# Summing h and h² for the layer norm: pair additions on VectorE and three TensorE rounds in place of four

## The chip, the core and the metric

The kernel runs on one core of a Trainium2 chip. The metric is the device time of one execution in microseconds; of several executions the median is given. The core's engines work from queues of their own and wait for each other through semaphores: TensorE (PE; its weight loads are shown apart as PEld), VectorE (DVE), ScalarE (ACT), GpSimd (POOL) and SyncE (SP, which issues the transfers here).

## What is computed

The reference is a stack of two gated cross-attentions and two feed-forward layers over `x` of 128 x 128 x 256. The change lies in the last of them alone:

```python
h = jnp.einsum('btd,hd->bth', x, absmean(W_fc))        # x: layer norm of the residual; h has 1024 features
h = jax.nn.gelu(h, approximate=False)
h = layernorm(h, ln_w, ln_b)                           # mean and variance over the 1024 features
return jnp.einsum('bth,dh->btd', h, absmean(W_proj))
x = x + jnp.tanh(g_ffn[1]) * _L1_ffn_ref(_layernorm(x, axis=-1), ...)
```

`absmean` makes the weights ternary. The layer norm over the 1024 features needs, for each token, the sum of h and the sum of h².

## The kernel before

The last stage is `ternary_ffn` (L1723 and after). It works through 32 quads `q`, a quad being four of the 128 rows of the batch, 512 tokens. Features lie on the partitions: the 1024 features of `h` are FC = 8 chunks `f` of 128 partitions x 512 tokens. The layer norm is not applied to `h`: the projection runs on the Gelu's output times `ln_w`, and mean and deviation come in at the end, as factors `ca` and `cb` of each token.

Every engine has a program written out by hand, in the order in which it is listed, with the loop of `steps` over the quads; `first` and `last` mark the quads at the ends. A step `f` of a quad is:

- TensorE: `hidden` (L1788, four bf16 matmuls into one of two PSUM banks `hb`), then `back` (L1800, eight bf16 matmuls into the output banks) for the chunk LAG = 3 earlier, which for f below 3 belongs to the quad before. `hidden` of chunk 0 waits for both low parts of its quad's input (`tl`). After f = 1 comes the second half sum of the quad before, after f = 3 `sums` (L1821), after f = 5 the first half sum of this quad, and after f = 4 and 6 `turn` (L1777), the transposes of the next quad's normalised input, both into one bank, so that the second waits for the first's low part.
- ScalarE, `chunk`: Gelu into `hf[:, f]` in fp32 (L1861), times `ln_w` as bf16 into `hT` (L1865), square into `hq[:, f]` (L1867). `high` (L1853) copies a transposed bank as bf16 ahead of chunks 5 and 7; `sum_out` (L1873) copies the finished sums to SBUF after chunk 1.
- VectorE, `chunk` (L1969): what bf16 lost of `h` times `ln_w`, as a second bf16 part. `low_part` (L1965): the same for the input. Around the chunks lie `stats` of the next quad (L1946, L1952) at f = 1, `normalise` (L1959) at f = 3, `moments` of the quad before (L1974 to L1980) at f = 4, and its output: `add` (L1984, L1986; the factors, and the waits for `back` and for the transfer of the quad before that) and `add_rows` for rows 0 and 1 at f = 5 and for rows 2 and 3 at f = 7 (L1995 and L1999, one each per row), both ahead of the low part of the same step.
- GpSimd: `deviation` (L1893, L1897) for the next quad's input, `deviation2` (L1902, L1906) for `h`, and `finish` (L1911), which adds a constant to each of the four output rows. SP then issues the quad's output transfer (L1934).

**The half sums** (`half_sum`, L1805 to L1816). Sums over features are sums over partitions, so they are matmuls with a stationary tile of ones, 32 columns wide, in fp32. The PSUM bank `sbank` is taken as four strips of 32 partitions, to which different matmuls can go at a time. The strips 0 and 1 take chunks of `hf`, the strips 2 and 3 chunks of `hq`. A round is one matmul in each of the four strips; 16 streams (8 of `hf`, 8 of `hq`) make four rounds, two per half sum. `sums` adds the strips up, through `share`, which holds 1/32 for partitions 0 to 63 in one column and for 64 to 127 in the other.

At the start of the stage GpSimd fills `share` with three memsets, and TensorE waits for them; VectorE does `stats(0)` and then waits for GpSimd's `deviation(0)`.

Of the kernel before, what the change touches and what calls it, by code (L numbers as in the profile page):

```python
# [49 lines left out]
def first(b, k):  # L50

    return isinstance(b, int) and b < k
# [1670 lines left out]
def ternary_ffn(nc, ctx, K):  # L1723
# [12 lines left out]
    def sb(name, shape, dt=F32):  # L1736
        return ctx.enter_context(nc.sbuf_tensor("h_" + name, shape, dt))

    def sem(name):
        return new_signal(nc, K, "h_" + name)  # L1740
# [9 lines left out]
    hT = sb("hT", [P, RH, 2, G], BF16)  # L1750
    s12 = sb("s12", [P, G])
    share = sb("share", [P, 2])
    m12, msq, var, ve2, rs2 = sb("m12", [P, 2 * SC]), sb("msq", [P, SC]), sb("var", [P, SC]), sb("ve2", [P, SC]), sb("rs2", [P, SC])
    ca, cb = sb("ca", [P, SC]), sb("cb", [P, SC])
    osb = sb("osb", [P, SC, D])
    tbank, sbank, hb, yb = banks[0], banks[1], banks[2:4], banks[4:8]
    (bns, mvs, ves, rss, xhs, tmm, th, tl, hmm, hfs, hqs, hh, hl, used, halves, s12s, sum_mm, m12s, msqs, vars_,
     ve2s, rs2s, cas, cbs, o1, o2, o3, stored, shares) = (sem(x) for x in (
        "bn", "mv", "ve", "rs", "xhat", "t_mm", "t_high", "t_low", "h_mm", "h", "h_square", "h_high", "h_low",
        "h_used", "h_half_summed", "h_sums", "sum_mm", "means", "mean_square", "variance", "ve2", "rs2",  # L1760
        "ca", "cb", "out1", "out2", "out3", "stored", "share"))
    outv = K.out.rearrange("(q s) p d -> q p s d", s=SC)

    def y_of(p, s):
# [3 lines left out]
    with nc.Block() as block:  # L1768

        @block.tensor  # L1770
        def _(pe):
            def turn(q, c):
                pe.wait_ge(xhs, q + 1)
                if c or not first(q, 1):
                    pe.wait_ge(tl, DC * q + c)
                for s in range(SC):
                    mm = pe.transpose(tbank[:, s * P:(s + 1) * P], xh[:, s, c * P:(c + 1) * P], K.ident[:, :])  # L1777
                mm.then_inc(tmm, 1)

            def hidden(q, p, f):  # L1780
                if f == 0:
                    pe.wait_ge(tl, DC * (q + 1))
                if f >= 2 or not first(q, 1):
                    pe.wait_ge(hfs, q * FC + f - 1)
                k = 0
                for part in range(2):
                    for c in range(DC):
                        mm = pe.matmul(hb[f % 2][:, :], wf[:, c, f * P:(f + 1) * P], xT[:, p, part, c, :],  # L1788
                                       start=k == 0, stop=k == 3)
                        k += 1  # L1790
                mm.then_inc(hmm, 1)

            def back(q, p, f):
                pe.wait_ge(hl, q * FC + f + 1)
                if f == 0 and not first(q, 2):
                    pe.wait_ge(o1, SC * (q - 1))

                for s in range(SC):
                    for part in range(2):
                        mm = pe.matmul(y_of(p, s), hT[:, f % RH, part, s * P:(s + 1) * P], wp[:, f, :],  # L1800
                                       start=f == 0 and part == 0 and s % 2 == 0,
                                       stop=f == FC - 1 and part == 1 and s % 2 == 1)
                mm.then_inc(used, 1)

            def half_sum(q, r):  # L1805

                pe.wait_ge(hqs, q * FC + (r + 1) * HALF)
                if r == 0 and not first(q, 1):
                    pe.wait_ge(m12s, q)
                for i in range(0, HALF, 2):  # L1810
                    for k, src in enumerate((hf, hq)):
                        for j in range(2):
                            at = 64 * k + 32 * j
                            mm = pe.matmul(sbank[at:at + 32, :], K.ones[:, 0:32], src[:, r * HALF + i + j, :],  # L1814
                                           start=r == 0 and i == 0, stop=r == 1 and i == HALF - 2)
                mm.then_inc(halves, 1)  # L1816

            def sums(q, p):
                pe.wait_ge(s12s, q + 1)
                for s in range(SC):  # L1820
                    mm = pe.matmul(sbank[:, 2 * s:2 * s + 2], s12[:, s * P:(s + 1) * P], share[:, :], start=True, stop=True)  # L1821
                mm.then_inc(sum_mm, 1)

            pe.wait_ge(shares, 3)
            turn(0, 0)
            turn(0, 1)
            for q, p, h in steps(pe, nq):
                for f in range(FC):
                    hidden(q, p, f)
                    if f >= LAG:  # L1830
                        back(q, p, f - LAG)
                    elif not first(q, 1):
                        back(q - 1, 1 - p, f + FC - LAG)
                    if f == 1 and not first(q, 1):
                        half_sum(q - 1, 1)
                    if f == 3 and not first(q, 1):
                        sums(q - 1, 1 - p)
                    if f == 5:
                        half_sum(q, 0)
                    if f in (4, 6) and not last(q, nq, 1):  # L1840
                        turn(q + 1, (f - 4) // 2)
            for f in range(FC - LAG, FC):
                back(nq - 1, 1, f)
            half_sum(nq - 1, 1)
            sums(nq - 1, 1)

        @block.scalar
        def _(act):
            def high(q, p, c):
                act.wait_ge(tmm, DC * q + c + 1)  # L1850
                if c == 0 and not first(q, 2):
                    act.wait_ge(hmm, (q - 1) * FC)
                act.activation(xT[:, p, 0, c, :], tbank[:, :], ACT.Copy).then_inc(th, 1)  # L1853

            def chunk(q, f):
                act.wait_ge(hmm, q * FC + f + 1)
                if not first(q, 1):
                    act.wait_ge(hl, (q - 1) * FC + f + 1)
                    if f % HALF == 0:
                        act.wait_ge(halves, 2 * (q - 1) + f // HALF + 1)  # L1860
                act.activation(hf[:, f, :], hb[f % 2][:, :], ACT.Gelu).then_inc(hfs, 1)  # L1861
                act.wait_ge(hfs, q * FC + f + 1)
                if f >= RH or not first(q, 1):
                    act.wait_ge(used, q * FC + f - RH + 1)
                act.activation(hT[:, f % RH, 0, :], hf[:, f, :], ACT.Copy, scale=lnw[:, f:f + 1]  # L1865
                               ).then_inc(hh, 1)
                act.activation(hq[:, f, :], hf[:, f, :], ACT.Square).then_inc(hqs, 1)  # L1867

            def sum_out(q):
                act.wait_ge(halves, 2 * q + 2)  # L1870
                if not first(q, 1):
                    act.wait_ge(sum_mm, q)
                act.activation(s12[:, :], sbank[:, :], ACT.Copy).then_inc(s12s, 1)  # L1873

            high(0, 0, 0)
            high(0, 0, 1)
            for q, p, h in steps(act, nq):
                for f in range(FC):
                    if f in (5, 7) and not last(q, nq, 1):
                        high(q + 1, 1 - p, (f - 5) // 2)  # L1880
                    chunk(q, f)
                    if f == 1 and not first(q, 1):
                        sum_out(q - 1)
            sum_out(nq - 1)

        @block.gpsimd
        def _(pool):
# [22 lines left out]
                    pool.wait_ge(o2, SC * q + s + 1)  # L1910
                    pool.tensor_tensor(osb[:, s, :], osb[:, s, :], gu2[:, :], ALU.add).then_inc(o3, 1)  # L1911

            pool.memset(share[:, :], 0.0).then_inc(shares, 1)
            pool.wait_ge(shares, 1)
            pool.memset(share[0:64, 0:1], 1.0 / 32).then_inc(shares, 1)
            pool.memset(share[64:P, 1:2], 1.0 / 32).then_inc(shares, 1)
            pool.wait_ge(shares, 3)
            deviation(0)
            for q, p, h in steps(pool, nq):
                if not last(q, nq, 1):  # L1920
# [18 lines left out]
        def _(dve):  # L1939
# [27 lines left out]
            def chunk(q, f):  # L1967
                dve.wait_ge(hh, q * FC + f + 1)
                dve.scalar_tensor_tensor(hT[:, f % RH, 1, :], hf[:, f, :], lnw[:, f:f + 1],  # L1969
                                         hT[:, f % RH, 0, :], ALU.mult, ALU.subtract).then_inc(hl, 1)  # L1970

            def moments(q):
                dve.wait_ge(sum_mm, q + 1)
                dve.tensor_scalar(m12[:, :].rearrange("p (k s) -> p k s", k=2),  # L1974
# [25 lines left out]
                                             ALU.mult, ALU.add).then_inc(o2, 1)  # L2000

            stats(0)
            normalise(0)
            low_part(0, 0, 0)
            low_part(0, 0, 1)
            for q, p, h in steps(dve, nq):
                for f in range(FC):
# [3 lines left out]
                        normalise(q + 1)  # L2011
                    if f == 4 and not first(q, 1):
                        moments(q - 1)
                    if f == 5 and not first(q, 1):
                        add(q - 1)
                        add_rows(q - 1, 1 - p, (0, 1))
                    if f == 7 and not first(q, 1):
                        add_rows(q - 1, 1 - p, (2, 3))
                    if f in (5, 7) and not last(q, nq, 1):
                        low_part(q + 1, 1 - p, (f - 5) // 2)  # L2020
                    chunk(q, f)
            moments(nq - 1)
            add(nq - 1)
            add_rows(nq - 1, 1, range(SC))
# [106 lines left out]
```

## Time and profile before

| | |
|---|---|
| median of 3 runs | 4103.44 us (4101.91 to 4105.87) |
| the profiled execution | 4104.81 us, of which its span is 4103.2 us |
| TensorE clock granted, mean over the span | 0.962 of full speed |
| busy share of the span | PE 90%, PEld 61%, DVE 62%, ACT 56%, POOL 42% |
| last stage | from about 3403 us to the end, 32 quads |
| output transfers | 32 of 512 KB, issued by SP |

The profile shows one execution. A busy engine is not an engine at its peak: matmuls are pipelined, and a matmul's listed duration reaches past the start of the next, so the cost of a matmul in a stream is the distance between two starts. The idle time of an engine is put down to what released it. A line such as L1814 is the line of the kernel that issued the instruction.

### The profile page before, as it was taken

What the parts mean: (1) busy time and instruction counts of PE and PEld (TensorE: products, weight loads), DVE (VectorE), ACT (ScalarE), POOL (GpSimd) and SP (SyncE); (2) the same over time, 40 slices, a digit from 0 to 9 for tenths busy, and PEclk for the clock granted to TensorE, in tenths of its full rate; (3) what the DMA queues carried; (4) which work ended last, traced back from release to release, by engine and by line L of the source; (5) the groups of instructions that cost most, each with busy time, mean ns of one, the idle gap of its engine ahead of it and who ended that gap; (6) DMA issues with size and microseconds to landing.
All of it is one profiled execution on the core that took longest, in us unless ns stands there. A gap on an engine that the chain in (4) does not pass through costs nothing. (4 is left out here: it accounts for less than half of the span.)

```text
span 4103.2 us, 90936 instructions
## 1 busy us (share of the span) xinstructions
PE 3694.9 (90%) x25376; PEld 2508.4 (61%) x25556; DVE 2530.6 (62%) x6213; ACT 2314.1 (56%) x7623; POOL 1705.1 (42%) x2108
## 2 busy tenths in 40 slices
PE   7999999999999999710999999998899798999998
PEld 4666666666666666410666666665566695555554
DVE  5888888888888888730333333333777335666665
ACT  4777777777777777445222222222454236777776
POOL 3555555555555555366011111100677631333333
PEclk9999999999999999855999999999999899999999
DMA  1111111111111111033111111111333351000000
GB/s 51 37 36 38 38 38 38 38 38 38 37 36 37 38 38 38 11 119 106 67 67 66 66 66 66 56 46 42 99 107 105 101 150 31 26 26 26 20 26 31
DMA packets 177818, 219.88 MB, mean 54 GB/s; under 512 B 25321, under 2 KB 144876, under 8 KB 177772
## 3 DMA queue, kind: packets, MB, share of 16 engines
q1 hardware_dynamic: 155916, 150.11, 12.0%
q0 software_dynamic: 16096, 48.25, 3.9%
q10 hardware_dynamic: 5760, 20.97, 1.3%
q8 instruction: 21, 0.34, 0.0%
q14 instruction: 25, 0.20, 0.0%
HBM read 143.62 MB, written 75.63 MB: 53 GB/s over the span
## 5 line engine op out<-in xcount | busy, mean ns | idle before, releaser
L525 ACT ACTIVATE a_pr<-a_bank,a_negm 128x128 f32<-128x128 f32 x2048 | 734.4, 393 | 334.5 <-PE a_bank L433 328.0
L344 POOL TENSOR_TENSOR a_km<-a_kT,a_headmask 128x1024 f32<-128x1024 f32 x256 | 596.4, 2351 | 201.8 <-DVE a_kT L645 201.8
L425 PE MATMUL a_bank<-a_km,a_qT 128*128 128x512 f32 x1024 | 578.9, 647 | 0.0
L1218 DVE SCALAR_TENSOR_TENSOR d_hT<-d_hb,d_hT 128x512 bf16<-128x512 f32 x320 | 219.0, 691 | 552.2 <-ACT d_hT L1188 552.2
L1188 ACT ACTIVATE d_hT<-d_hb 128x512 bf16<-128x512 f32 x320 | 190.4, 597 | 557.7 <-PE d_hb L1139 556.3
L1139 PE MATMUL d_hb<-d_tT,d_w 128*128 128x512 bf16 x1820 | 446.7, 380 | 39.9 <-DVE d_hT L1218 31.6
L525 ACT ACTIVATION_READ_ACCUMULATOR a_pr<-a_bank,a_negm 128x1 f32 x2048 | 475.6, 232 | 0.0
L1151 PE MATMUL d_yb<-d_w,d_hT 128*128 128x256 bf16 x3840 | 458.4, 273 | 0.0
L631 DVE TENSOR_REDUCE a_negm<-a_bank 128x4 f32<-128x512 f32 x512 | 351.9, 687 | 164.8 <-PE a_bank L425 84.2
L1151 PEld LDWEIGHTS d_yb<-d_w,d_hT 128*128 128x128 bf16 x3840 | 375.7, 98 | 94.7
L636 DVE TENSOR_TENSOR a_pT<-a_bank,a_pT 128x512 bf16<-128x512 f32 x512 | 350.6, 685 | 8.7 <-ACT a_pT L549 1.3
L1969 DVE SCALAR_TENSOR_TENSOR h_hT<-h_hf,h_lnw,h_hT 128x512 bf16<-128x512 f32 x256 | 192.5, 752 | 226.4 <-ACT h_hT L1865 226.4
L549 ACT ACTIVATE a_pT<-a_bank 128x512 bf16<-128x512 f32 x512 | 328.5, 642 | 0.4 <-PE a_bank L433 0.4
L433 PE MATMUL a_bank<-ident,a_pr 128*128 128x128 f32 x2048 | 325.4, 282 | 0.0
L1139 PEld LDWEIGHTS d_hb<-d_tT,d_w 128*128 128x128 bf16 x1920 | 184.9, 98 | 220.8 <-DVE d_hT L1218 51.2
L1788 PE MATMUL h_bank<-h_xT,h_wf 128*128 128x512 bf16 x945 | 249.6, 381 | 55.7 <-DVE h_xT L1965 48.9
L1112 POOL CAST d_w<-d_staging 128x2048 bf16<-128x2048 f32 x14 | 26.4, 1885 | 602.3 <-PE d_yb L1151 559.7
L1800 PE MATMUL h_bank<-h_wp,h_hT 128*128 128x256 bf16 x2048 | 265.1, 273 | 0.6 <-DVE h_hT L1969 0.6
L1800 PEld LDWEIGHTS h_bank<-h_wp,h_hT 128*128 128x128 bf16 x2048 | 200.3, 98 | 78.0 <-DVE h_hT L1969 0.9
L1356 POOL DMA_INDIRECT e_eo<-eout,e_at x128 | 128.3, 1002 | 269.0 <-DVE e_at L1443 234.0
L351 POOL TENSOR_SCALAR a_ve<-a_mv 128x1 f32<-128x1 f32 x128 | 24.5, 192 | 515.7 <-DVE a_mv L683 515.7
L1861 ACT ACTIVATE h_hf<-h_bank 128x512 f32<-128x512 f32 x256 | 150.8, 589 | 130.2 <-PE h_bank L1788 117.5
(272 smaller groups left out, 7980.5 us busy)
## 6 DMA issues: line engine op xcount, KB each, us to landing
d_rows<-disp SPq DMA_DIRECT2D x41, 512.0 KB, 3.2
disp<-a_zeros SPq DMA_DIRECT2D x128, 160.0 KB
eout<-d_ys ACTq DMA_DIRECT2D x40, 512.0 KB, 2.6
a_xin<-x SPq DMA_DIRECT2D x128, 128.0 KB
a_cin<-ctx SPq DMA_DIRECT2D x128, 128.0 KB
e_cin<-ctx SPq DMA_DIRECT2D x128, 128.0 KB
g_cin<-ctx SPq DMA_DIRECT2D x128, 128.0 KB, 2.3
out<-h_osb SPq DMA_DIRECT2D x32, 512.0 KB, 2.9
```

The lines of the kernel that those rows point to most:

```text
L344: pool.tensor_tensor(km[:, p, c * HC:(c + 1) * HC, :], kT[:, c, :].unsqueeze(1).broadcast_to([P, HC, P]), headmask[:, :, :], ALU.mult).the ...
L425: pe.matmul(sbank[u % 2][:, :], qT[:, p, c, :], km[:, p, u * UNIT:(u + 1) * UNIT, :], start=False, stop=True).then_inc(smm, 1)
L433: mm = pe.transpose(tbank[u % 2][:, j * P:(j + 1) * P], pr[:, u % 2, j, :], K.ident[:, :])
L525: ex = act.activation(pr[:, u % 2, j, :], sbank[u % 2][:, j * P:(j + 1) * P], ACT.Exp, bias=negm[:, u % 2, j:j + 1], accum_out=den[:, p, u ...
L549: act.activation(pT[:, u % 2, 0, :, :].rearrange("p a k -> p (a k)"), tbank[u % 2][:, :], ACT.Copy).then_inc(pTa, 1)
L631: dve.tensor_reduce(negm[:, u % 2, :], sbank[u % 2][:, :].rearrange("p (a k) -> p a k", k=P), AX.X, ALU.max, negate=True).then_inc(negs, 1)
L636: dve.tensor_tensor(pT[:, u % 2, 1, :, :].rearrange("p a k -> p (a k)"), tbank[u % 2][:, :], pT[:, u % 2, 0, :, :].rearrange("p a k -> p ( ...
L1139: mm = pe.matmul(bank[:, 0:G], w1[:, ep, wp, c * FF + f * P:c * FF + (f + 1) * P], tT[:, tp, c, :], start=k == 0, stop=k == 5)
L1151: mm = pe.matmul(yb[s][:, 0:D], hT[:, f % RING, hp, s * P:(s + 1) * P], w2[:, ep, wp, f * D:(f + 1) * D], start=f == 0 and hp == 0 and wp ...
L1218: dve.scalar_tensor_tensor(hT[:, f % RING, 1, :], hb[f % 2][:, 0:G], 0.0, hT[:, f % RING, 0, :], ALU.max, ALU.subtract).then_inc(hl, 1)
L1788: mm = pe.matmul(hb[f % 2][:, :], wf[:, c, f * P:(f + 1) * P], xT[:, p, part, c, :], start=k == 0, stop=k == 3)
L1800: mm = pe.matmul(y_of(p, s), hT[:, f % RH, part, s * P:(s + 1) * P], wp[:, f, :], start=f == 0 and part == 0 and s % 2 == 0, stop=f == FC ...
```

## The change

`hf` chunks are added in pairs on VectorE, in place: chunk 2i becomes chunk 2i plus chunk 2i + 1, after both have been squared and cast. That leaves 4 streams of `hf` and 8 of `hq`, 12 in three rounds: one round in the first half sum (two pairs, two squares), two in the second. Any strip now can take either kind: the stationary tile `pick[:, k]` has ones in its first 16 columns for `hf` (k = 0) and in its last 16 for `hq` (k = 1), zeros elsewhere. `share` then has to separate 16 partitions from 16; it is made from a pattern that TensorE transposes and VectorE copies. On VectorE the output rows 0 and 1 move from f = 5 to behind chunk 6, rows 2 and 3 from f = 7, ahead of the low part, to behind chunk 7 and its pair addition; `add` moves from f = 5 to f = 6.

```diff
+    pick = sb("pick", [P, 2, 32])
+    pattern = sb("pattern", [P, P])
...
             def half_sum(q, r):
 
-                pe.wait_ge(hqs, q * FC + (r + 1) * HALF)
-                if r == 0 and not first(q, 1):
-                    pe.wait_ge(m12s, q)
-                for i in range(0, HALF, 2):
-                    for k, src in enumerate((hf, hq)):
-                        for j in range(2):
-                            at = 64 * k + 32 * j
-                            mm = pe.matmul(sbank[at:at + 32, :], K.ones[:, 0:32], src[:, r * HALF + i + j, :],
-                                           start=r == 0 and i == 0, stop=r == 1 and i == HALF - 2)
+                pe.wait_ge(hps, q * HALF + 2 * r + 2)
+                if r == 0:
+                    pe.wait_ge(hqs, q * FC + 2)
+                    if not first(q, 1):
+                        pe.wait_ge(m12s, q)
+                    streams = (((0, 0),), ((0, 2),), ((1, 0),), ((1, 1),))
+                else:
+                    pe.wait_ge(hqs, (q + 1) * FC)
+                    streams = (((0, 4), (1, 4)), ((0, 6), (1, 5)), ((1, 2), (1, 6)), ((1, 3), (1, 7)))
+                for turn_ in range(len(streams[0])):
+                    for strip in range(4):
+                        k, f = streams[strip][turn_]
+                        mm = pe.matmul(sbank[32 * strip:32 * strip + 32, :], pick[:, k, :], (hf, hq)[k][:, f, :],
+                                       start=r == 0, stop=r == 1 and turn_ == 1)
                 mm.then_inc(halves, 1)
...
-            pe.wait_ge(shares, 3)
+            pe.wait_ge(shares, 8)
+            pe.transpose(sbank[:, 0:P], pattern[:, :], K.ident[:, :]).then_inc(patterned, 1)
+            pe.wait_ge(shares, 10)
             turn(0, 0)
...
                 if not first(q, 1):
                     act.wait_ge(hl, (q - 1) * FC + f + 1)
-                    if f % HALF == 0:
-                        act.wait_ge(halves, 2 * (q - 1) + f // HALF + 1)
+                    if f in (0, 2):
+                        act.wait_ge(halves, 2 * (q - 1) + f // 2 + 1)
...
-            pool.memset(share[:, :], 0.0).then_inc(shares, 1)
-            pool.wait_ge(shares, 1)
-            pool.memset(share[0:64, 0:1], 1.0 / 32).then_inc(shares, 1)
-            pool.memset(share[64:P, 1:2], 1.0 / 32).then_inc(shares, 1)
-            pool.wait_ge(shares, 3)
+            pool.memset(pick[:, :, :], 0.0).then_inc(shares, 1)
+            pool.memset(pattern[:, :], 0.0).then_inc(shares, 1)
+            pool.wait_ge(shares, 2)
+            for k in range(2):
+                pool.memset(pick[:, k, 16 * k:16 * k + 16], 1.0).then_inc(shares, 1)
+            for i in range(4):
+                pool.memset(pattern[:, 32 * i:32 * i + 16], 1.0 / 16).then_inc(shares, 1)
+            pool.wait_ge(shares, 8)
             deviation(0)
...
+            def pair_rows(q, i):
+                dve.wait_ge(hqs, q * FC + 2 * i + 2)
+                dve.tensor_tensor(hf[:, 2 * i, :], hf[:, 2 * i, :], hf[:, 2 * i + 1, :], ALU.add).then_inc(hps, 1)
+
...
             stats(0)
+            dve.wait_ge(patterned, 1)
+            dve.tensor_copy(share[:, 0:1], sbank[:, 0:1]).then_inc(shares, 1)
+            dve.tensor_scalar(share[:, 1:2], sbank[:, 0:1], -1.0, 1.0 / 16, ALU.mult, ALU.add).then_inc(shares, 1)
             normalise(0)
...
                     if f == 4 and not first(q, 1):
                         moments(q - 1)
-                    if f == 5 and not first(q, 1):
-                        add(q - 1)
-                        add_rows(q - 1, 1 - p, (0, 1))
-                    if f == 7 and not first(q, 1):
-                        add_rows(q - 1, 1 - p, (2, 3))
                     if f in (5, 7) and not last(q, nq, 1):
                         low_part(q + 1, 1 - p, (f - 5) // 2)
+                    if f == 6 and not first(q, 1):
+                        add(q - 1)
                     chunk(q, f)
+                    if f % 2:
+                        pair_rows(q, f // 2)
+                    if f in (6, 7) and not first(q, 1):
+                        add_rows(q - 1, 1 - p, (2 * (f - 6), 2 * (f - 6) + 1))
```

## Rows read from the trace of the kernel before

**Rows 1.** One quad as a stretch: busy us and instructions per engine, granted clock, DMA share.
```profile
3685.10:3706.20 21.10, 19.46 (x142) 11.67 (x144) 13.75 (x36) 15.83 (x27) 7.06 (x9) 1.00 0.07 25
```

**Rows 2.** Groups by line, 3350 to 4103 us: busy us, mean ns, idle before, releasers.
```profile
L1788 PE MATMUL h_bank<-h_xT,h_wf 128*128 128x512 bf16 x945 | 249.6, 381 | 55.7 <-DVE h_xT L1965 48.9 <-issue 4.0 <-DVE h_hT L1969 1.1
```

**Rows 3.** Timeline around a first half sum: start us, duration us, engine, line.
```profile
3697.69 0.58 ACT L1853 ACTIVATE h_xT<-h_bank 128x512 bf16<-128x512 f32 x1
...
3697.96 0.22 DVE L1984 TENSOR_SCALAR h_ca<-h_rs,gates 128x4 f32<-128x4 f32 x1
...
3698.78 0.72 ACT L1865 ACTIVATE h_hT<-h_hf,h_lnw 128x512 bf16<-128x512 f32 x1
3698.85 0.11 PEld L1814 LDWEIGHTS h_bank<-h_hf,ones 128*32 128x32 f32 x2 [0.21 <-issue]
3698.85 0.62 PE L1814 MATMUL h_bank<-h_hf,ones 128*32 128x512 f32 x2
...
3699.30 0.60 PE L1814 MATMUL h_bank<-h_hf,ones 128*32 128x512 f32 x2
...
3699.73 0.60 PE L1814 MATMUL h_bank<-h_hf,ones 128*32 128x512 f32 x2
...
3700.70 1.04 PE L1788 MATMUL h_bank<-h_xT,h_wf 128*128 128x512 bf16 x4
```

**Rows 4.** Timeline from chunk 6 of that quad to chunk 3 of the next.
```profile
3703.16 0.75 DVE L1969 SCALAR_TENSOR_TENSOR h_hT<-h_hf,h_lnw,h_hT 128x512 bf16<-128x512 f32 x1 [1.65 <-ACT h_hT L1865]
...
3703.56 0.58 ACT L1853 ACTIVATE h_xT<-h_bank 128x512 bf16<-128x512 f32 x1
...
3703.83 0.87 DVE L1995 SCALAR_TENSOR_TENSOR h_osb<-h_bank,h_ca,xres 128x256 f32<-128x256 f32 x2
...
3705.17 2.16 POOL L1911 TENSOR_TENSOR h_osb<-h_osb,h_gu 128x256 f32<-128x256 f32 x2 [3.08 <-DVE h_osb L1999]
...
3705.41 0.68 DVE L1965 TENSOR_TENSOR h_xT<-h_bank,h_xT 128x512 bf16<-128x512 f32 x1
3706.01 0.74 DVE L1969 SCALAR_TENSOR_TENSOR h_hT<-h_hf,h_lnw,h_hT 128x512 bf16<-128x512 f32 x1
...
3706.46 0.81 PE L1788 MATMUL h_bank<-h_xT,h_wf 128*128 128x512 bf16 x3 [1.67 <-DVE h_xT L1965]
...
3707.51 0.37 SPq L1934 DMA_DIRECT2D out<-h_osb  x1
...
3708.95 0.75 DVE L1969 SCALAR_TENSOR_TENSOR h_hT<-h_hf,h_lnw,h_hT 128x512 bf16<-128x512 f32 x1 [2.20 <-ACT h_hT L1865]
...
3712.23 1.02 POOL L1897 TENSOR_TENSOR h_rs<-h_ve,half 128x4 f32<-128x4 f32 x1 [0.16 <-POOL h_ve L1893]
...
3714.28 0.75 DVE L1969 SCALAR_TENSOR_TENSOR h_hT<-h_hf,h_lnw,h_hT 128x512 bf16<-128x512 f32 x1 [2.27 <-ACT h_hT L1865]
...
3714.95 1.38 DVE L1959 TENSOR_SCALAR h_xh<-xres,h_mv,h_rs 128x256 f32 x4
```

**Rows 5.** Two lines over the span: duration ns min/median/max, first and last start.
```profile
L1969 DVE SCALAR_TENSOR_TENSOR h_hT<-h_hf,h_lnw,h_hT x256: 718/751/1217, 3417.5 to 4085.1; 128x512 bf16<-128x512 f32 x128
...
L1999 DVE SCALAR_TENSOR_TENSOR h_osb<-h_u,h_cb,h_osb x128: 473/477/946, 3445.7 to 4096.9; 128x256 f32<-128x256 f32 x128
```

**Rows 6.** DMA issues of the last stage: KB each, median us to landing.
```profile
out<-h_osb SPq DMA_DIRECT2D x32, 512.0 KB, 2.9
```

**Rows 7.** Timeline of the start of the stage.
```profile
3404.19 0.10 POOL L1913 MEMSET h_share<- 128x2 f32 x1 [87.53 <-POOLq L101]
...
3407.60 1.38 DVE L1959 TENSOR_SCALAR h_xh<-xres,h_mv,h_rs 128x256 f32<-128x256 f32 x4 [1.54 <-POOL h_rs L1897]
...
3409.13 1.09 PE L1777 MATMUL h_bank<-ident,h_xh 128*128 128x128 f32 x4 [6.55 <-DVE h_xh L1959]
```

**Rows 8.** Timeline of the tail.
```profile
4084.84 2.03 POOL L1911 TENSOR_TENSOR h_osb<-h_osb,h_gu 128x256 f32<-128x256 f32 x2 [2.87 <-DVE h_osb L1999]
...
4093.66 1.66 DVE L1995 SCALAR_TENSOR_TENSOR h_osb<-h_bank,h_ca,xres 128x256 f32<-128x256 f32 x4
```

More of the change, by code:

```diff
@@ L1757, in ternary_ffn @@
     (bns, mvs, ves, rss, xhs, tmm, th, tl, hmm, hfs, hqs, hh, hl, used, halves, s12s, sum_mm, m12s, msqs, vars_,
-     ve2s, rs2s, cas, cbs, o1, o2, o3, stored, shares) = (sem(x) for x in (
+     ve2s, rs2s, cas, cbs, o1, o2, o3, stored, shares, hps, patterned) = (sem(x) for x in (
         "bn", "mv", "ve", "rs", "xhat", "t_mm", "t_high", "t_low", "h_mm", "h", "h_square", "h_high", "h_low",
         "h_used", "h_half_summed", "h_sums", "sum_mm", "means", "mean_square", "variance", "ve2", "rs2",
-        "ca", "cb", "out1", "out2", "out3", "stored", "share"))
+        "ca", "cb", "out1", "out2", "out3", "stored", "share", "h_paired", "pattern"))
     outv = K.out.rearrange("(q s) p d -> q p s d", s=SC)
```

## The prediction

> **What bounds the kernel now.** I read the page's busy shares first, then one group of four rows of the batch ("quad") of the last stage as a stretch, the groups by line, the timeline of that quad, and the start and tail of the stage. In one quad, 21.10 us long, TensorE is busy for 19.46 us, ScalarE for 15.83, VectorE for 13.75 and GpSimd for 7.06, at a granted clock of 1.00 [rows 1]. Quads follow each other 32 times, so the stage is a TensorE loop with one hole. The groups by line put the hole at L1788, the hidden matmuls: 55.7 us idle, 48.9 of them released by VectorE's L1965, the low part of the next quad's input [rows 2]: 1.5 us per quad.
>
> The timeline shows the loop's only long chain off TensorE. Hidden chunk 6 starts at 3700.70, behind the first half sum [rows 3]. Its Gelu and bf16 copy follow on ScalarE; the copy releases VectorE's chunk 6 at 3703.16; two output rows follow from 3703.83; then the low part, 3705.41 to 3706.09; TensorE resumes at 3706.46 after 1.67 idle [rows 4]. The transposed bank had been copied out by 3704.14 (3703.56 plus 0.58), so the output rows delay the low part by 1.27. From the resumption to the next hidden chunk 6 TensorE works through.
>
> **Rounds.** Before, each half sum has two rounds of four strips, each round in two passes. Passes start at 3698.85, 3699.30 and 3699.73, a fourth follows, and the next hidden matmul starts at 3700.70 [rows 3]: 1.85 in all, of which 0.45 to the second pass, 0.43 for each of the next two, 0.54 to leave. Afterwards the first half sum has one round, the second still two. A lone round costs 0.45 + 0.54 = 0.99, so 0.86 goes. From both sides: half of 1.85 is 0.93; if the lone round's end showed its matmul's 0.62 instead of 0.54, 0.78 would go. I take 0.86, since the inner passes repeat at 0.43. It lies on the path in every quad, just ahead of hidden chunk 6: 32 x 0.86 = 27.5 us (25.0 to 29.8). Entering and leaving the strips stays twice a quad.
>
> **Pair additions.** Four 128x512 fp32 additions per quad, both inputs in SBUF. The trace has none. Nearest is L1969, same size, two SBUF inputs: 718/751/1217 ns [rows 5]. The upper end is its 1.22, the lower 0.48, the median of L1999 with half the columns [rows 5]. I take 0.75. VectorE's quad becomes 13.75 + 3.0 = 16.8 of 20.2: not full, so only the places matter. The Trainium skill, VectorE: DVE Perf Modes (section on the TRN2 errata), gives (N+151)/0.96 ns for such an addition, 691 ns as an estimate for N = 512; the sum would be the same.
>
> Each addition waits for ScalarE's square, which starts with VectorE's own chunk and is shorter, so the wait is met; behind it queue the next chunk and, once, the low part.
> - Pair 2 (f = 5). With the output rows gone from here, low part 0 can start when its bank is copied out (3697.69 plus 0.58) and `add` moves behind. Chunk 5 waits for its copy (3698.78 plus 0.72) and ends at 3700.3; pair 2 ends by 3701.0; the two small `add` operations (0.42, formerly from 3697.96) by 3701.4. Chunk 6 is wanted at 3703.16 - 0.86 = 3702.3 [rows 3, 4]. Slack 0.9; at 1.22 still 0.4.
> - Pair 1 (f = 3) follows the normalisation (3714.95 plus 1.38) and chunk 3, so it ends by 3717.8. The half sum that now waits for it, with hidden chunk 6 queued behind, came at 3698.85, so 21.10 later, 3719.95. Slack 2.1.
> - Pair 3 (f = 7) follows chunk 7, which ends at 3706.75, while GpSimd's output additions run until 3707.33 [rows 4]; held by them it ends by 3708.1. The second half sum comes two hidden and two output steps after the resumption, near 3709.9: slack 1.8.
> - Pair 0 (f = 1) falls into VectorE's idle 2.27 ahead of chunk 2 [rows 4].
>
> **Order on VectorE.** Output rows 2 and 3 (1.58, now from 3703.83 to 3705.41) move behind pair 3, so chunk 0 moves from 3708.95 to 3709.7, or 3710.2 if a GpSimd addition holds it. Statistics, chunk 1 and GpSimd's power move by at most 1.2: the power ends at 3714.45 instead of 3713.25, and the normalisation that needs it is at 3714.95 [rows 4]. Covered by 0.5; if not, normalisation, then the transposes, would be late next. The output transfer, issued at 3707.51, moves some 4 us; with 2.9 us to landing [rows 6] it is home by 3714.5, some five ahead of the next `add`, near 3719. SP queues nothing else; GpSimd's next deviation waits for the statistics anyway.
>
> At f = 7 the low part is now written ahead of output rows 2 and 3, but rows 0 and 1 now stand between chunk 6 and that low part. The chain is again chunk, two rows, low part: **the 1.67 stays**, only 0.86 earlier. ScalarE's wait for the second half sum moves from chunk 4 to chunk 2; its copy of the sums, just ahead of chunk 2, waits for the same half sum already: nothing.
>
> **Start.** Five more GpSimd memsets (0.10 for the one shown; at 0.25 they would end by 3406), one transpose (four take 1.09 there) and two small VectorE operations end by about 3407; VectorE waits until 3407.60 for the first power, and the transposes until 3409.13 [rows 7]. Nothing; a microsecond once if that cover failed.
>
> **Tail.** The last half sum waits for pair 3, which GpSimd's additions, until 4086.87, may hold some 0.2 too long; then rows 2 and 3 of quad 30, their additions and transfer end near 4093.5, about when VectorE starts quad 31's outputs, 4093.66 [rows 8]. I put +0.5 (0 to 1.2).
>
> **Sum.** 4104.81 - 27.5 + 0.5 = 4077.8 against the profiled execution, which lies 1.4 above the median of the runs, 4103.44; so 4076.4.
>
> **Rivals.**
> - *GpSimd blocks VectorE on the chain.* L1969 takes 1.217 at its worst, in the tail beside a GpSimd addition, 0.751 otherwise [rows 5, 8]. One such hit per quad between chunk 6 and the low part gives back 0.47 x 31 = 14.6: 4091. Against it: the same order, rows then low part, shows no such delay now (low part 0.68 and chunk 7 0.74 beside GpSimd's 2.16 [rows 4]); the new additions meet GpSimd only behind chunk 7. The Trainium skill, SBUF — State Buffer (Who interferes with whom), says that a VectorE instruction with two SBUF inputs and a GpSimd one that reads SBUF block each other fully, and that issue order decides; the tail's 1.217 agrees, and by that rule pair 3 is held.
> - *The boundary wait goes too.* If the low part ran ahead of all output rows, 1.27 x 31 = 39 us more: 4037. The program order speaks against it.
> - *Nothing comes back.* If VectorE, not TensorE, released chunk 6, the 0.86 would become waiting. That needs pair 2 to end 0.9 + 0.86 late, an addition of 2.5 us: 4104.
> - *Slower: mixed strips don't overlap.* Two of the three rounds now hold different stationary columns in different strips, where all strips held the same ones. If only strips with equal columns ran side by side, a mixed round would cost 1.72: two of them add 1.72, the saved round takes off 0.86, +27.5 in all, 4131. It decides from a mixed round of 1.29. Against it: each strip gets a load of its own already, the first two at 3698.85, and different moving tiles run together [rows 3]. Equal contents can't show more.
>
> **How the numbers follow.** Forecast 0.86; GpSimd on the chain 0.04 (4091, still faster); boundary wait 0.03; nothing 0.04; slower 0.03. About 0.2%, 8 us, is what a measurement of this kernel can tell from no change. Faster 0.93, same 0.04, slower 0.03. The range: 29.8 saved gives 4074; 25.0 saved, 0.7 more in the tail and 1 at the start give 4081; the runs shown spread by 2 to either side: 4071 to 4083. It leaves out only the rivals.
>
> **What would show it.** Right: the first half sum takes 1.0; quads are 20.2 apart; L1788's idle time on the low part stays near 1.5 a quad; the additions take 0.7, the one behind chunk 7 or the chunk 0 after it near 1.2; VectorE's chunk 6 is still released by ScalarE. Wrong: passes of a mixed round 0.86 apart; TensorE idle ahead of a half sum, released by VectorE; a boundary wait that grew or vanished; normalisation released by GpSimd, and transposes late.

## The result and the profile after

The changed kernel takes 4076.4 us (median of 4 runs, 4075.21 to 4079.73), the kernel before on the same chip 4103.88 (4 runs): a ratio of 0.9932, with a 95% interval of 0.9919 to 0.9944, 27.5 us less. The profiled execution took 4079.73 us, 3.3 above the median, with a span of 4078.1. Its last stage starts 1.7 later than before, at 3405.90 instead of 3404.19 [rows 7], behind stages that the change leaves alone; from there to the end of the span it takes 672.2 us instead of 699.0: 26.8 less.

One quad of the changed kernel as a stretch, from one `sum_out` to the next (length, then busy us and instructions of PE, PEld, VectorE, ScalarE and GpSimd, granted clock, DMA share, GB/s). It answers to [rows 1]:

```profile
3681.62:3701.88 20.26, 18.82 (x137) 11.42 (x136) 16.63 (x40) 15.83 (x28) 8.45 (x8) 1.00 0.08 26
```

0.84 less time and four more VectorE instructions. (TensorE's busy time differs by only 0.64 because two records of matmuls are missing in the stretch before: at two places three of four `hidden` matmuls are listed.) By the starts of its weight loads, averaged over 30 quads, every step of TensorE's loop is the same before and after to 0.01 us, but for the first half sum, which goes from 1.85 to 1.00. The groups by line of the last stage, from 3350 us on (busy us, mean ns, idle before and its releasers), answer to [rows 2] and [rows 5]:

```profile
L1790 PE MATMUL h_bank<-h_xT,h_wf 128*128 128x512 bf16 x1024 | 264.9, 382 | 45.3 <-DVE h_xT L1977 45.1
L1981 DVE SCALAR_TENSOR_TENSOR h_hT<-h_hf,h_lnw,h_hT 128x512 bf16<-128x512 f32 x256 | 205.1, 801 | 112.8 <-ACT h_hT L1874 112.6
L1920 POOL TENSOR_TENSOR h_osb<-h_osb,h_gu 128x256 f32<-128x256 f32 x128 | 151.9, 1207 | 197.0 <-DVE h_osb L2015 197.0
L1986 DVE TENSOR_TENSOR h_hf<-h_hf 128x512 f32<-128x512 f32 x128 | 88.1, 688 | 0.0
```

Lines have moved: `hidden` is L1790, the low part L1977, VectorE's chunk L1981, `pair_rows` L1986, GpSimd's output addition L1920. The hole at `hidden` on the boundary from quad to quad, the boundary wait, is still there, 45.1 us on the low part or 1.46 at each of 31 boundaries. That the 48.9 of before are more is a matter of records: at about every second boundary of that trace the first of the four `hidden` matmuls is missing, as in the 1.67 of [rows 4], where the weight load already starts at 3706.23. Where all four are there, the wait before is 1.43 to 1.52, but for the last boundary:

```profile
3685.12 1.03 PE L1788 MATMUL h_bank<-h_xT,h_wf 128*128 128x512 bf16 x4 [1.43 <-DVE h_xT L1965]
...
3706.23 0.55 PEld L1788 LDWEIGHTS h_bank<-h_xT,h_wf 128*128 128x128 bf16 x4 [1.73 <-issue]
```

The 128 additions take 0.688 us each, 2.75 a quad.

The timeline of that quad, from the first half sum to the next quad's power (start us, duration us), answers to [rows 3] and [rows 4]:

```profile
3689.78 0.62 PE L1821 MATMUL h_bank<-h_hf,h_pick 128*32 128x512 f32 x2
3689.80 0.62 PE L1821 MATMUL h_bank<-h_hq,h_pick 128*32 128x512 f32 x2
...
3690.24 0.60 PE L1821 MATMUL h_bank<-h_hf,h_pick 128*32 128x512 f32 x2
...
3690.78 1.04 PE L1790 MATMUL h_bank<-h_xT,h_wf 128*128 128x512 bf16 x4
3691.14 0.69 DVE L1986 TENSOR_TENSOR h_hf<-h_hf 128x512 f32<-128x512 f32 x1
...
3693.24 0.75 DVE L1981 SCALAR_TENSOR_TENSOR h_hT<-h_hf,h_lnw,h_hT 128x512 bf16<-128x512 f32 x1 [1.07 <-ACT h_hT L1874]
...
3693.91 0.87 DVE L2011 SCALAR_TENSOR_TENSOR h_osb<-h_bank,h_ca,xres 128x256 f32<-128x256 f32 x2
...
3695.25 2.77 POOL L1920 TENSOR_TENSOR h_osb<-h_osb,h_gu 128x256 f32<-128x256 f32 x2 [5.40 <-DVE h_osb L2015]
...
3695.49 0.68 DVE L1977 TENSOR_TENSOR h_xT<-h_bank,h_xT 128x512 bf16<-128x512 f32 x1
3696.09 0.74 DVE L1981 SCALAR_TENSOR_TENSOR h_hT<-h_hf,h_lnw,h_hT 128x512 bf16<-128x512 f32 x1
...
3696.31 1.03 PE L1790 MATMUL h_bank<-h_xT,h_wf 128*128 128x512 bf16 x4 [1.45 <-DVE h_xT L1977]
3696.74 0.68 DVE L1986 TENSOR_TENSOR h_hf<-h_hf 128x512 f32<-128x512 f32 x1
...
3698.69 2.06 POOL L1920 TENSOR_TENSOR h_osb<-h_osb,h_gu 128x256 f32<-128x256 f32 x2 [0.67 <-DVE h_osb L2015]
...
3699.03 1.12 DVE L1981 SCALAR_TENSOR_TENSOR h_hT<-h_hf,h_lnw,h_hT 128x512 bf16<-128x512 f32 x1
...
3702.68 1.26 POOL L1906 TENSOR_TENSOR h_rs<-h_ve,half 128x4 f32<-128x4 f32 x1 [0.16 <-POOL h_ve L1902]
...
3705.08 1.38 DVE L1971 TENSOR_SCALAR h_xh<-xres,h_mv,h_rs 128x256 f32 x4
```

The lone mixed round enters at 3689.78, its second pass starts 0.46 later, and the next hidden matmul follows at 3690.78: 1.00 instead of 1.85. The strips with `hf` and those with `hq` start within 0.02 of each other. Chunk 6 (3693.24) is still released by ScalarE, after 1.07 of VectorE's idle time, and the chain of chunk, two rows and low part is the old one. Beside and behind the low part, GpSimd's first two additions last 2.77 instead of 2.16 [rows 4], and chunk 0 lasts 1.12 instead of 0.75.

Start and tail of the stage, for [rows 7] and [rows 8]:

```profile
3405.90 0.15 POOL L1922 MEMSET h_pick<- 128x64 f32 x1 [86.94 <-POOLq L101]
...
3410.83 1.09 PE L1779 MATMUL h_bank<-ident,h_xh 128*128 128x128 f32 x4 [3.85 <-DVE h_xh L1971]
...
4061.00 1.21 DVE L1986 TENSOR_TENSOR h_hf<-h_hf 128x512 f32<-128x512 f32 x1
...
4062.27 0.11 PEld L1821 LDWEIGHTS h_bank<-h_hf,h_pick 128*32 128x32 f32 x2 [0.36 <-DVE h_hf L1986]
```

From the first memset to the transposes 4.93 us pass, before 4.94. In the tail the last pair addition is held by GpSimd (1.21), and the last half sum waits 0.36 for it.

### The profile page after: what moved, and what is told of

It is laid out like the page before. It is cut to its first block and busy times, and to the rows that moved or that the text cites. A ratio compares the mean times of both kernels' runs of the same rounds, so it can differ in the third digit from the quotient of the medians.

```text
span 4078.1 us, 90832 instructions
## 1 busy us (share of the span) xinstructions
PE 3685.2 (90%) x25301; PEld 2500.5 (61%) x25301; DVE 2622.3 (64%) x6343; ACT 2314.7 (57%) x7623; POOL 1741.7 (43%) x2113
## 5 line engine op out<-in xcount | busy, mean ns | idle before, releaser
L1139 PE MATMUL d_hb<-d_tT,d_w 128*128 128x512 bf16 x1920 | 462.8, 381 | 34.3 <-DVE d_hT L1218 31.7
L1790 PE MATMUL h_bank<-h_xT,h_wf 128*128 128x512 bf16 x1024 | 264.9, 382 | 45.3 <-DVE h_xT L1977 45.1
L1981 DVE SCALAR_TENSOR_TENSOR h_hT<-h_hf,h_lnw,h_hT 128x512 bf16<-128x512 f32 x256 | 205.1, 801 | 112.8 <-ACT h_hT L1874 112.6
L1920 POOL TENSOR_TENSOR h_osb<-h_osb,h_gu 128x256 f32<-128x256 f32 x128 | 151.9, 1207 | 197.0 <-DVE h_osb L2015 197.0
```

Source lines behind the costliest of these rows:

```text
L1139: mm = pe.matmul(bank[:, 0:G], w1[:, ep, wp, c * FF + f * P:c * FF + (f + 1) * P], tT[:, tp, c, :], start=k == 0, stop=k == 5)
```

## The experiments

The theory is the prediction's: one round fewer on TensorE's path is the whole gain, and additions and order on VectorE are hidden. Its rivals here: the gain has another source, such as the order; the cover is so thin that GpSimd or one more addition ends it.

### The round alone

The kernel before, with the second round of the first half sum left out (so chunks 2 and 3 of h and h² are missing in the sums); nothing else is changed:

```diff
-                for i in range(0, HALF, 2):
+                for i in range(0, HALF, 2)[:1 + r]:
```

> The kernel before, with the first half sum cut to its first round (chunks 2 and 3 of h and of its square are left out of the sums); no pair additions, no new order, the old stationary ones. Theory (the gain is one round per quad, and additions, order and start cost nothing): quads 20.25 us apart, 27.5 us less than before, about 4076, the same as the changed kernel within 2 us. Rival (additions or the later output rows take part of the gain): this kernel is clearly faster than the changed one, by what they cost. Rival (the round is worth less than 0.86 and the new order gives the rest): well above 4080.

Measured: 4075.32 us (5 runs), ratio 0.9928 (0.9915 to 0.9942) against 4104.73. The round by itself gives the whole gain, 29 us; what pairs, order and start cost together is the distance to the changed kernel, 0.9928 against 0.9932, which the intervals don't tell from nothing.

### The order alone

The kernel before, with four rounds and no additions, but VectorE's new order:

```diff
-                    if f == 5 and not first(q, 1):
-                        add(q - 1)
-                        add_rows(q - 1, 1 - p, (0, 1))
-                    if f == 7 and not first(q, 1):
-                        add_rows(q - 1, 1 - p, (2, 3))
...
+                    if f == 6 and not first(q, 1):
+                        add(q - 1)
                     chunk(q, f)
+                    if f in (6, 7) and not first(q, 1):
+                        add_rows(q - 1, 1 - p, (2 * (f - 6), 2 * (f - 6) + 1))
```

> The kernel before with the new order on VectorE alone: low part 0 without output rows ahead of it, rows 0 and 1 behind chunk 6, rows 2 and 3 behind chunk 7; all four rounds, no pair additions. Theory: rows still stand between chunk 6 and the second low part, so the boundary wait stays at 1.5 us per quad and the time at 4103.9, within 3. Rival (the order helps by itself): faster by more than 8 us and a smaller boundary wait.

Measured: 4103.6 us (11 runs), ratio 0.9996 (0.9987 to 1.0005). By itself the order is worth nothing.

### How much VectorE can still take ahead of chunk 6

The changed kernel with one more addition ahead of pair 2, or three; their sums go to a tile that nothing reads:

```diff
...
                 dve.wait_ge(hqs, q * FC + 2 * i + 2)
+                for j in range(1 if i == 2 else 0):
+                    dve.tensor_tensor(junk[:, j, :], hf[:, 2 * i, :], hf[:, 2 * i + 1, :], ALU.add).then_inc(junks, 1)
```

> The changed kernel with one more addition of the same size ahead of pair 2, its result unused. Theory (VectorE is idle 1.07 us ahead of chunk 6, and an addition in a row of others costs 0.61): hidden, 4076 within 3. Rival (additions cost their time): 0.61 x 32 = 20 us more, 4096.

Measured: 4077.36 us (4 runs), ratio 0.9932 (0.9917 to 0.9947), that of the changed kernel. One more fits; of the 1.07 ahead of chunk 6, 0.48 are left, and ScalarE still releases it:

```profile
3691.74 0.75 DVE L1982 SCALAR_TENSOR_TENSOR h_hT<-h_hf,h_lnw,h_hT 128x512 bf16<-128x512 f32 x1 [0.48 <-ACT h_hT L1875]
```

With `range(3 if i == 2 else 0)`:

> The changed kernel with three more additions ahead of pair 2, results unused. Theory: 1.83 us against 1.07 of idle time, chunk 6 is 0.76 late in every quad, the boundary wait grows to some 2.2 us, and the quads to 21.0 us where the granted clock stays full: 4100. If, as with the old order, TensorE's clock falls to half behind waits above 2 us, the quads in which it does are 2.2 us longer still and the total lands between 4110 and 4140. Rival (the chain through VectorE is not the limit): below 4085.

Measured: 4132.14 us (4 runs), ratio 1.0066 (1.0051 to 1.0082): slower than the kernel before. Its timeline at one boundary, and two neighbouring quads of the same kernel as stretches:

```profile
3691.38 0.75 DVE L1982 SCALAR_TENSOR_TENSOR h_hT<-h_hf,h_lnw,h_hT 128x512 bf16<-128x512 f32 x1 [0.30 <-DVE h_cb L2005]
...
3694.43 1.31 PE L1791 MATMUL h_bank<-h_xT,h_wf 128*128 128x512 bf16 x4 [2.45 <-DVE h_xT L1978]
```

```profile
3657.47:3678.74 21.27, 18.61 (x134) 11.40 (x136) 18.45 (x43) 15.81 (x27) 7.91 (x8) 1.00 0.07 25
3678.74:3701.68 22.94, 20.29 (x134) 12.06 (x136) 19.55 (x44) 15.94 (x28) 9.64 (x10) 0.93 0.13 45
```

Chunk 6 is now released by VectorE itself, behind `add`, and TensorE waits 2.45 instead of 1.45. That 1.0 is what separates the quads at full clock from those of the changed kernel (21.27 against 20.26). The other quads take 1.7 more at a mean granted clock of 0.93. Of the 31 quads 13 are of that kind, so 31 x 1.0 + 13 x 1.7 = 53, against 52.2 between the two profiled executions. The expected total holds, its terms less well: the wait was expected at 2.2, and a quad with the lower clock at 2.2 more. The slack ahead of chunk 6 lies between one addition and three, as the 1.07 in its row says.

### The old order with the additions

The changed kernel with VectorE's order of before; additions and three rounds stay:

```diff
+                    if f == 5 and not first(q, 1):
+                        add(q - 1)
+                        add_rows(q - 1, 1 - p, (0, 1))
+                    if f == 7 and not first(q, 1):
+                        add_rows(q - 1, 1 - p, (2, 3))
...
-                    if f == 6 and not first(q, 1):
-                        add(q - 1)
                     chunk(q, f)
...
-                    if f in (6, 7) and not first(q, 1):
-                        add_rows(q - 1, 1 - p, (2 * (f - 6), 2 * (f - 6) + 1))
```

> The changed kernel with the old order of output rows and low parts; pair additions and three rounds stay. Theory: VectorE's slack ahead of chunk 6 shrinks from 1.07 us to about 0.15 (two output rows of 1.6 lie ahead of chunk 5 again), but does not vanish: 4076 to 4079. Rival (the new order is what makes room for the additions): chunk 6 is released by VectorE itself, and the quads are 0.2 us or more longer, 4083 or above.

Measured: 4132.67 us (5 runs), ratio 1.007 (1.0056 to 1.0084): the expectation fails by over 50 us, and the rival in it, that the new order makes room for the additions, is borne out. The profiled execution is the shortest of the five, at 4124.66. Its timeline at a boundary, then three quads, then a microsecond inside the second of them as a stretch:

```profile
3708.13 2.76 POOL L1920 TENSOR_TENSOR h_osb<-h_osb,h_gu 128x256 f32<-128x256 f32 x2 [2.01 <-DVE h_osb L2015]
...
3709.62 0.68 DVE L1986 TENSOR_TENSOR h_hf<-h_hf 128x512 f32<-128x512 f32 x1
...
3710.23 1.22 DVE L1981 SCALAR_TENSOR_TENSOR h_hT<-h_hf,h_lnw,h_hT 128x512 bf16<-128x512 f32 x1
...
3713.76 1.04 PE L1790 MATMUL h_bank<-h_xT,h_wf 128*128 128x512 bf16 x4 [2.06 <-DVE h_xT L1977]
```

```profile
3698.46:3719.33 20.87, 18.81 (x137) 11.41 (x136) 16.48 (x40) 15.82 (x27) 8.42 (x9) 1.00 0.07 25
3719.33:3742.65 23.32, 20.71 (x137) 12.00 (x136) 17.46 (x41) 16.10 (x28) 9.90 (x10) 0.93 0.07 22
3895.86:3917.50 21.64, 19.03 (x137) 11.37 (x136) 16.71 (x40) 15.99 (x28) 9.04 (x9) 1.00 0.07 24
```

```profile
3737.00:3738.00 1.00, 1.00 (x7) 0.74 (x5) 0.00 (x0) 0.89 (x2) 0.12 (x1) 0.50 0.00 0
```

With rows 0 and 1 at f = 5, GpSimd adds them (from 3708.13, until 3710.89) just when pair 2 and chunk 6 are due. Chunk 6, back to back behind pair 2, takes 1.22 instead of 0.75, and it is on the chain: TensorE waits 2.06 instead of 1.45, and this quad at full clock takes 20.87, 0.61 more than in the changed kernel. In others the transposes wait too, and the boundary wait is 2.25: 21.64. Behind some of these longer waits the granted clock then falls to 0.50, the 1.2 GHz level, as in the last stretch above; such quads, 11 of 31 in this profiled execution, are over 22.5 us, and the one shown takes 1.7 more than one at full clock behind the same wait (23.32 against 21.64). By the starts of the weight loads, 30 quads are 45 us longer than in the changed kernel: 21 of them lie in the boundary wait, 6 at the transposes and 18 in the steps with the lower clock.

### The old order, with GpSimd later

The same, but GpSimd's additions of the output start once all four rows are there:

```diff
                 for s in range(SC):
-                    pool.wait_ge(o2, SC * q + s + 1)
+                    pool.wait_ge(o2, SC * q + SC)
```

> The changed kernel with the old order on VectorE, as in the third experiment, but GpSimd adds its constant only when all four output rows are there, so that it no longer works beside chunk 6. Theory (the old order lost its time because GpSimd's addition holds chunk 6, 1.22 us in place of 0.75, and the longer wait lets the clock fall): chunk 6 takes 0.75 again, the boundary wait falls from 2.1 to below 1.8, the clock stays full, quads of 20.3 to 20.5: 4078 to 4086. Rival (pair 2 and two output rows are simply too much work ahead of chunk 6): still 4120 or more, chunk 6 late without being held.

Measured: 4091.58 us (5 runs), ratio 0.9965 (0.9951 to 0.9978): slower than the expected 4078 to 4086, and far from the rival's 4120. The timeline, and one quad:

```profile
3695.20 0.23 DVE L2000 TENSOR_SCALAR h_ca<-h_rs,gates 128x4 f32<-128x4 f32 x1 [0.90 <-POOL h_rs L1915]
...
3698.14 0.42 PEld L1779 LDWEIGHTS h_bank<-ident,h_xh 128*128 128x128 f32 x4 [0.42 <-DVE h_xT L1977]
...
3699.27 0.74 DVE L1981 SCALAR_TENSOR_TENSOR h_hT<-h_hf,h_lnw,h_hT 128x512 bf16<-128x512 f32 x1
...
3702.33 1.03 PE L1790 MATMUL h_bank<-h_xT,h_wf 128*128 128x512 bf16 x4 [1.79 <-DVE h_xT L1977]
```

```profile
3686.93:3707.90 20.97, 18.84 (x134) 11.37 (x136) 16.88 (x40) 15.95 (x28) 7.33 (x9) 1.00 0.07 25
```

Chunk 6 is back at 0.74, the wait falls from 2.06 to 1.79, and the clock stays at 1.00: 41 of the 56 us come back. So GpSimd's addition was on the chain, and with its hold went the half clock. The rest is the old order itself: at f = 5 `add` (which waits 0.90 for GpSimd's power), two rows, the low part, chunk 5 and pair 2 stand in one queue, so chunk 6 starts behind pair 2 without a gap, and the transposes wait for the first low part. The expectation had left the transposes out. By the starts of TensorE's weight loads, averaged over 30 quads, the wait ahead of the transposes makes a quad 0.35 longer than in the changed kernel and the boundary 0.28, and no other step differs: 30 x 0.63 = 19, the whole of what the last stage takes more (691.2 us from its first memset, against 672.2).

### The boundary wait: output rows behind the low part

The prediction's second rival made true: the changed kernel with rows 0 and 1 moved behind the low part of f = 7, ahead of chunk 7, and rows 2 and 3 left behind pair 3:

```diff
+                    if f == 7 and not first(q, 1):
+                        add_rows(q - 1, 1 - p, (0, 1))
                     chunk(q, f)
...
-                    if f in (6, 7) and not first(q, 1):
-                        add_rows(q - 1, 1 - p, (2 * (f - 6), 2 * (f - 6) + 1))
+                    if f == 7 and not first(q, 1):
+                        add_rows(q - 1, 1 - p, (2, 3))
```

> The changed kernel with output rows 0 and 1 moved once more, from behind chunk 6 to behind the second low part (ahead of chunk 7); nothing else. Theory (these two rows are the boundary wait): the low part starts when ScalarE has copied the bank, 1.25 us earlier; about 0.35 of the 1.45 us of TensorE's wait stays, as ScalarE's chain is next; 31 x 1.1 = 34 us less than the changed kernel, about 4042. Rival (the wait is ScalarE's or TensorE's own, and VectorE is only the last named): no more than 8 us off. Rival (chunk 7 and pair 3, now behind the rows, hold up the second half sum): TensorE waits there instead, gain below 20.

Measured: 4052.24 us (4 runs), ratio 0.9872 (0.9856 to 0.9887): 24 less than the changed kernel, not 34. Timeline and groups by line:

```profile
3703.51 1.03 PE L1790 MATMUL h_bank<-h_xT,h_wf 128*128 128x512 bf16 x4 [0.28 <-DVE h_xT L1977]
...
3704.64 2.04 POOL L1920 TENSOR_TENSOR h_osb<-h_osb,h_gu 128x256 f32<-128x256 f32 x2 [5.21 <-DVE h_osb L2015]
...
3704.87 1.22 DVE L1981 SCALAR_TENSOR_TENSOR h_hT<-h_hf,h_lnw,h_hT 128x512 bf16<-128x512 f32 x1
...
3706.01 1.21 DVE L1986 TENSOR_TENSOR h_hf<-h_hf 128x512 f32<-128x512 f32 x1
...
3707.28 0.11 PEld L1821 LDWEIGHTS h_bank<-h_hf,h_pick 128*32 128x32 f32 x2 [0.40 <-DVE h_hf L1986]
```

```profile
L1790 PE MATMUL h_bank<-h_xT,h_wf 128*128 128x512 bf16 x1024 | 264.9, 382 | 8.1 <-DVE h_xT L1977 7.7
...
L1971 DVE TENSOR_SCALAR h_xh<-xres,h_mv,h_rs 128x256 f32 (+1 forms) x128 | 44.2, 409 | 11.5 <-POOL h_rs L1906 11.5
```

The boundary wait does go: 7.7 us on the low part instead of 45.1. But GpSimd now adds while chunk 7 and pair 3 run, and holds both (1.22 and 1.21); the second half sum waits for pair 3, and the normalisation, with the transposes behind it, waits for GpSimd's power. By the starts of the weight loads a quad gains 1.24 at the boundary and loses 0.20 at the second half sum and 0.18 at the transposes: the theory holds for the wait, and the second rival takes its part of the gain.

### GpSimd behind the pairs

The last experiment's kernel, with GpSimd's output additions behind pair 3:

```diff
                     if f == 7 and not first(q, 1):
+                        pool.wait_ge(hps, q * HALF + HALF)
                         finish(q - 1)
```

> The fourth experiment's kernel (output rows behind the second low part) with one wait more: GpSimd starts a quad's four additions only behind pair 3 of the next quad. Theory (with the boundary wait gone, the next limits are chunk 7 and pair 3, both held by GpSimd, which make the second half sum 0.2 late and, through chunk 0 and the statistics, the normalisation 0.2 late): chunk 7 0.75, pair 3 0.68, quads 19.1 in place of 19.45, 31 x 0.35 = 11 us less, 4041. Rival (GpSimd's own later end delays its power and so the normalisation): the normalisation waits longer for GpSimd, and the time is 4052 or above.

Measured: 4041.66 us (5 runs), ratio 0.9843 (0.983 to 0.9857), as expected: the best version, 64 us below the kernel before (4105.26 beside it) and 35 below the changed one. The timeline and a quad:

```profile
3699.07 1.03 PE L1790 MATMUL h_bank<-h_xT,h_wf 128*128 128x512 bf16 x4 [0.28 <-DVE h_xT L1978]
...
3700.43 0.74 DVE L1982 SCALAR_TENSOR_TENSOR h_hT<-h_hf,h_lnw,h_hT 128x512 bf16<-128x512 f32 x1
3701.09 0.68 DVE L1987 TENSOR_TENSOR h_hf<-h_hf 128x512 f32<-128x512 f32 x1
...
3701.94 3.62 POOL L1920 TENSOR_TENSOR h_osb<-h_osb,h_gu 128x256 f32<-128x256 f32 x4 [7.12 <-DVE h_hf L1987]
...
3703.76 1.22 DVE L1982 SCALAR_TENSOR_TENSOR h_hT<-h_hf,h_lnw,h_hT 128x512 bf16<-128x512 f32 x1
```

```profile
3704.63:3723.64 19.01, 18.61 (x134) 11.41 (x136) 17.05 (x40) 15.82 (x27) 7.05 (x9) 1.00 0.08 28
```

Chunk 7 and pair 3 run at 0.74 and 0.68, chunk 0 is held instead (1.22), which nobody misses, and TensorE is busy for 18.61 of 19.01. Both losses of the experiment before are gone from TensorE's steps, and the boundary keeps its 1.24. The normalisation still waits for GpSimd's power, the rival's sign, but nothing of TensorE's waits behind it.

### The boundary wait without the additions

The kernel before, four rounds, no additions, with that row order:

```diff
-                    if f == 5 and not first(q, 1):
+                    if f in (5, 7) and not last(q, nq, 1):
+                        low_part(q + 1, 1 - p, (f - 5) // 2)
+                    if f == 6 and not first(q, 1):
                         add(q - 1)
+                    if f == 7 and not first(q, 1):
                         add_rows(q - 1, 1 - p, (0, 1))
+                    chunk(q, f)
                     if f == 7 and not first(q, 1):
                         add_rows(q - 1, 1 - p, (2, 3))
...
-                    chunk(q, f)
```

> The kernel before (four rounds, no pair additions) with the output rows as in the fourth experiment: rows 0 and 1 behind the second low part, rows 2 and 3 behind chunk 7. Theory (the boundary wait is due to the output rows alone and stood ready to be taken without the pairs): wait falls from 1.57 to 0.3, nothing else becomes late, as VectorE has 2.7 us per quad more room than with the pairs: 31 x 1.25 = 39 us less than before, 4065. Rival (part of it is lost to GpSimd's holds as with the pairs): 31 x 0.8 = 25 less, 4079.

Measured: 4067.25 us (5 runs), ratio 0.9909 (0.9895 to 0.9922) against 4104.27. The groups by line have the boundary wait at 7.7 us instead of 48.9:

```profile
L1788 PE MATMUL h_bank<-h_xT,h_wf 128*128 128x512 bf16 x1024 | 264.9, 382 | 8.1 <-DVE h_xT L1965 7.7
```

So the boundary wait was due to the output rows alone; without it the kernel before gains 37, more than the change does, and round and row order add up: 27 + 37 = 64, which is what the version with both, and GpSimd behind the pairs, has gained.

## Why the prediction was right

The forecast was 4076.4 and the median is 4076.4; the runs spread by some 2 us, so the last digits agree by chance. The terms are what can be judged.

**The round.** Predicted 0.86 a quad; the first half sum went from 1.85 to 1.00, quads from 21.10 to 20.26, no other step of TensorE's loop changed, and the round taken out alone gives the whole gain. The slower rival, mixed strips one after the other, is out: both kinds of strip start within 0.02, and the second pass follows after 0.46, not 0.86.

**The pair additions.** Predicted 0.75, measured 0.688; behind one another they cost 0.6 from start to start, which is what one more takes off the slack. The sum doesn't change, as they are hidden. The 0.691 that the prediction worked out from the Trainium skill, VectorE: DVE Perf Modes (section on the TRN2 errata), is closer than the nearest row was. Slack ahead of chunk 6: predicted 0.9, in the trace 1.07, and bracketed by the experiments, since one more addition leaves 0.48 of it and costs nothing, and three cost 1.0 a quad.

**Who holds whom.** One step failed in its detail. Pair 3 was to be held by GpSimd and to end late; it takes 0.68 in the loop, and it is GpSimd's addition beside it that gets longer (2.77 for two). Held is chunk 0, 1.12, which the prediction had named as the other place for it. Neither is on the chain, so the sum kept its value; only in the tail is the pair addition held, as predicted. The Trainium skill, SBUF — State Buffer (Who interferes with whom), says that of a two-input VectorE instruction and a GpSimd one that reads SBUF, whichever issues first holds the other off. The traces agree in both directions. Where GpSimd's addition is already running, VectorE's 0.75 becomes 1.22. Where chunk 7 started 0.02 ahead of GpSimd's second addition and pair 3 followed without a gap, both kept their 0.74 and 0.68, and that addition took 1.91, the first one 0.91. The prediction named the issue order, but worked out a hold on VectorE only.

**The order on VectorE.** Costed at nothing, and by itself it is worth nothing. But beside the additions it is what keeps them hidden: with the old order the same additions and rounds give 4132.67. The rival "GpSimd blocks VectorE on the chain" was given 0.04, because rows and low part had shown no hold in that order; that was right for the order as written, and the rival is real one step earlier in the other order, on chunk 6: 41 of the 56 us between the two orders came back when GpSimd's additions were moved away.

**Boundary wait, start and tail.** The wait stayed: 1.46 on average. The prediction's own 1.67 and 48.9 / 31 = 1.58 read it too long, as records are missing there; by the weight loads it is the same before and after. No term of the sum hangs on its size. The rival that it goes was priced at 39; made true, it is worth 37 without the additions, and beside them 24, or 35 once GpSimd starts behind the pairs. The normalisation kept its cover: the power ends at 3703.94, 1.14 ahead of it, where 0.5 had been predicted. The start costs nothing (4.93 against 4.94). For the tail 0.5 was put: 32 x 0.86 = 27.5 less the 26.8 of the stage leaves 0.7 for the tail and all else.

## What to carry to other kernels

A round of matmuls that stands between two steps of a full TensorE loop is worth its start-to-start distance in every pass, and work moved to another engine is free only as long as the one instruction TensorE waits for still starts on time; read its idle time in the timeline and test it with one dummy instruction more. Where two engines hold each other off, place them by the chain: let the additions nobody waits for start behind the instruction on the chain, even at the price of an extra wait. And look at what stands between a releasing instruction and what it releases: the two output rows ahead of the low part cost more than the round that was saved.

## What the runs showed of the chip

TensorE's granted clock fell inside the loop in two of the kernels, the one with the old order and the one with three more additions, though TensorE is busy there for 18.81 of 20.87 us and 18.61 of 21.27 in a quad at full clock. Behind waits of 2.05 to 2.55 us at the boundary it runs at 0.50, the 1.2 GHz level, in some quads, as in the one-microsecond stretch above, and not in others. With the old order that is so in 9 of 13 quads with a wait of 2.25 to 2.27 and in 2 of 14 with one of 2.05 to 2.17; with three more additions in 13 of 28 with 2.38 to 2.55, and there the waits ahead of either kind are alike. With waits up to 1.80, in the changed kernel and in the one with the old order and a later GpSimd, no quad is lengthened in this way. The price is 1.7 us per such quad, read from quads behind equal waits (23.32 against 21.64, 22.94 against 21.27), more than the longer wait itself costs. What decides between two equal waits was not tried.
